# Attention sums: 32-by-32 block turns on VectorE and four accumulating products with WO in place of transposes on TensorE

## Chip, cores and metric

The kernel runs on all 8 cores of one Trainium2 chip, each core with its own share of the work and no exchange between them. The metric is the device time of the slowest core, in microseconds (us).

## What is computed

One layer on x of shape 2 x 1024 x 128, in float32: layer norm, then causal attention with 16 heads of width 8, and beside it a dense product in quantised fp8; both are added to x.

```python
xn = _layernorm(x, axis=-1)
Q, K, V = (heads(WQ), heads(WK), heads(WV))          # 16 heads, D_K = 8
score = jnp.einsum('bhqd,bhkd->bhqk', Q, K) / sqrt(D_K) + causal mask
score = jnp.exp(score - jnp.max(score, axis=-1, keepdims=True))
score = score / jnp.sum(score, axis=-1, keepdims=True)
out = jnp.einsum('bhqk,bhkd->bhqd', score, V).transpose(0, 2, 1, 3).reshape(B, S, E)
attention = out @ WO
dense = fp8_gemm(xn, kernel) + bias
return x + attention + dense
```

## The kernel before

Each core has 256 of the queries of one batch entry (`QT = 2` tiles of 128) and all 1024 keys. The 16 heads are worked in four groups of four (`NG = 4`, `J = 4`), called group 0 to 3 here. For a group the kernel makes three kinds of passes on TensorE, which a string, `ORDER`, lays out by hand; the other engines take their work in the same order.

- **A**: scores in query layout, only to find each query's maximum. There are ten A passes to a group, A0 to A9. Each writes one of a ring of three PSUM banks (`ps_a`), and VectorE reduces it (`take_max`, lines 580 and 584). A bank can be written again once its reader has freed it. Behind A9, five tiny VectorE operations (lines 593 to 603) cut the maximum into parts, and **T** on TensorE (`turn_max`, lines 771 and 779) turns them into rows; the turned bank is copied to `qz` (ScalarE, but VectorE for group 3).
- **S**: scores in key layout, five steps to a group (line 817, with a mask at 826). ScalarE takes the exponential of each step (line 496).
- **V**: the product of those exponentials with V (line 838), five steps to a group, accumulated in one PSUM bank, `ps_out`. Each head has 32 rows there: 8 of sums over V, one of the sum of the exponentials (V is stored with a column of ones), and the rest unused. Columns are the 256 queries.

S, V and the other operations are written below as S(3,1): group 3, step 1. When V(g,4) is done, ScalarE copies `ps_out` to `raw` (line 486; in two halves for the last group, line 489). Then comes **O**, `turn_out`: two float32 transposes on TensorE (line 795, or 791 for the last group), one for each query tile, so that queries lie on the partitions. VectorE inverts the sums (640, 652) and multiplies (643, 654) into `att`. When all four groups are in `att`, TensorE transposes it back (line 878), ScalarE copies it to `attT` (513), TensorE multiplies with WO (line 881), VectorE adds the rest (line 659) and SP stores the result.

O of group 0 stands between V(2,3) and V(2,4); O of groups 1 and 2 stand together behind V(3,0); O of group 3 follows the last V. The dense product D runs after T of group 3. VectorE's list is made from the same string: a reduction for each A, a copy for T, three or four operations for each O.

Of the kernel before, what the change touches and what calls it, by code (L numbers as in the profile page):

```python
# [18 lines left out]
fp32 = mybir.dt.float32  # L19
# [9 lines left out]
H = 16  # L29
# [8 lines left out]
J = 4  # L38
# [97 lines left out]
def plan():  # L136

    names = {"T": "turn", "S": "scores", "V": "values", "O": "turn out", "D": "dense", "x": "turn x", "p": "project", "v": "project v"}
# [9 lines left out]
UNITS = [op for op in PLAN if op[0] in ("A", "turn", "turn out", "dense")]  # L148
UNIT_AT = {unit: u for u, unit in enumerate(UNITS)}
# [3 lines left out]

def layer_kernel(nc, xk, xq, w_in, wf, s_in, s_k, bias, consts_in, bits_in, out):
    ctx = ExitStack()
    with ctx:
# [17 lines left out]
        rstd = sb("rstd", [128, NT], fp32)  # L174
        w_sb = sb("w_sb", [128, 4, D], fp32)
        xnT = sb("xnT", [128, COLS], fp32)
# [12 lines left out]
        max_parts = sb("max_parts", [128, NG, NS, HALF], bf16)  # L189
        raw = sb("raw", [128, NG, SQ], fp32)  # L190
        sums_inverse = sb("sums_inverse", [128, NG, QT, J], fp32)
        att = sb("att", [128, QT, H, DK], fp32)
        attT = sb("attT", [128, SQ], fp32)
        wf_sb = sb("wf_sb", [128, D], bf16)
# [67 lines left out]
        probs_free = sem("probs_free")  # L262
        out_free = sem("out_free")
        out_turned = sem("out_turned")
        sums_ready = sem("sums_ready")
        att_ready = sem("att_ready")
        att_turned = sem("att_turned")
        attT_ready = sem("attT_ready")
# [49 lines left out]
        def _(sp):  # L318
# [26 lines left out]
        def _(pool):  # L345
# [55 lines left out]
            take_low(2)  # L401

            pool.wait_ge(f_loaded, 64)
            pool.wait_ge(factors_ready, 3)
# [10 lines left out]
        def _(act):  # L415
            load_x(act, 1, xk[0])
            for n in range(2):
                act.dma_start(w_sb[:, 2 * n:2 * n + 2, :], w_in[:, 2 * n:2 * n + 2, :]).then_inc(w_loaded[n], 16)
            act.dma_start(bits[:], bits_in).then_inc(bits_loaded, 16)
# [81 lines left out]
            for op in PLAN:  # L501
                if op[0] == "scores":
                    exponentiate(op[1])
                elif op[0] == "turn" and op[1] in TURN_ON_ACT:
                    u = UNIT_AT[op]
                    act.wait_ge(bank_ready, u + 1)
                    write_queries(op[1], lambda to, bank: act.activation(to, bank, ACT.Copy), ps_a[:, u % A_RING, :]  # L507
                                  ).then_inc(max_rows, 1)
                elif op[0] == "values" and op[1] % NSTEP == NSTEP - 1:
                    take_out(op[1] // NSTEP)  # L510
            for t in range(QT):
                act.wait_ge(att_turned, t + 1)
                act.activation(attT[:, t * 128:(t + 1) * 128], ps_attT[:, t, :], ACT.Copy).then_inc(attT_ready, 1)

        @block.vector
        def _(dve):
# [87 lines left out]


            steps_left = []
            for u, unit in enumerate(UNITS):
                g = unit[1]
                bank = ps_a[:, u % A_RING, :]
# [4 lines left out]
                if unit[0] == "turn" and g in TURN_ON_ACT:  # L614
                    continue
                if unit == ("turn out", NG - 1):
                    continue
# [13 lines left out]
                elif unit[0] == "turn":  # L631
                    write_queries(g, dve.tensor_copy, bank).then_inc(max_rows, 1)
                elif unit[0] == "dense":
# [3 lines left out]
                else:  # L637

                    heads = bank[:, 0:SQ].rearrange("p (t j e) -> p t j e", t=QT, j=J)
                    dve.reciprocal(sums_inverse[:, g, :, :], heads[:, :, :, DK]).then_inc(sums_ready, 1)  # L640
                    dve.wait_ge(sums_ready, g + 1)
                    for t in range(QT):
                        last = dve.tensor_tensor(att[:, t, J * g:J * (g + 1), :], heads[:, t, :, 0:DK],
                                                 sums_inverse[:, g, t, :].unsqueeze(2).broadcast_to([128, J, DK]), ALU.mult)
                    last.then_inc(bank_free, 1)
                    if g == NG - 2:
                        dve.wait_ge(bias_added, 1)
                        dve.tensor_tensor(x_dense[:], xs[:, 0:QT, :], dense_bias[:], ALU.add).then_inc(x_added, 1)
            for t in range(QT):
                dve.wait_ge(out_turned, t + 1)  # L650
                heads = ps_a[:, (len(UNITS) - 1 + t) % A_RING, 0:128].rearrange("p (j e) -> p j e", j=J)
                dve.reciprocal(sums_inverse[:, NG - 1, t, :], heads[:, :, DK]).then_inc(sums_ready, 1)
                dve.wait_ge(sums_ready, NG + t)
                dve.tensor_tensor(att[:, t, J * (NG - 1):, :], heads[:, :, 0:DK],
                                  sums_inverse[:, NG - 1, t, :].unsqueeze(2).broadcast_to([128, J, DK]), ALU.mult).then_inc(att_ready, 1)
            dve.wait_ge(x_added, 1)
            for t in range(QT):
                dve.wait_ge(y_ready, t + 1)
                dve.tensor_tensor(y[:, t, :], ps_y[:, t, :], x_dense[:, t, :], ALU.add).then_inc(y_done, 1)

        @block.tensor
        def _(pe):
# [119 lines left out]

            def turn_out(g):

                u = UNIT_AT["turn out", g]
                wait_bank(u)
                if g == NG - 1:
                    wait_used(u + 1 - A_RING)
                    for t in range(QT):
                        pe.wait_ge(out_free, g + 1 + t)  # L790
                        pe.transpose(ps_a[:, (u + t) % A_RING, 0:128], raw[:, g, t * 128:(t + 1) * 128], const("eye")).then_inc(out_turned, 1)
                    return
                pe.wait_ge(out_free, g + 1)
# [59 lines left out]
            for op in PLAN:  # L853
# [8 lines left out]
                elif op[0] == "turn":  # L862
                    turn_max(op[1])
                elif op[0] == "dense":
                    dense_product()
                elif op[0] == "turn out":
                    turn_out(op[1])
                elif op[0] == "scores":
                    scores(op[1])
                else:  # L870
                    values(op[1])

            pe.wait_ge(probs_ready, NSTEP * NG)
            for t in range(QT):
                pe.wait_ge(att_ready, t + 1)
                pe.transpose(ps_attT[:, t, :], att[:, t, :, :].rearrange("p h d -> p (h d)"), const("eye")).then_inc(att_turned, 1)
            for t in range(QT):
# [68 lines left out]
```

## Time and profile before

| what | value |
|---|---|
| median of 3 runs (lowest to highest) | 61.08 us (60.88 to 61.17) |
| the profiled execution | 61.01 us, span of its slowest core (core 2) 59.5 us |
| spans of the 8 cores | 58.6 to 59.5 us |
| busy in core 2's span | TensorE 51.1 us, VectorE 38.4, ScalarE 32.6, GpSimd 28.6 |

All times below are from the start of core 2's span, unless another core is named. The span runs from the first to the last instruction of a core; the 1.5 us beyond it lie around the program. "PE" is TensorE's matmuls, "PEld" its weight loads, "DVE" VectorE, "ACT" ScalarE, "SPq" the issue of a DMA by SyncE. Matmul ends are modelled, so the starts are the firmer reading.

### The profile page before, as it was taken

Reading aid. Unit: us, or ns where it says so; the run is one execution under the profiler, and the core shown is the slowest. Engines: PE = TensorE matmul, PEld = TensorE weight load, DVE = VectorE, ACT = ScalarE, POOL = GpSimd, SP = SyncE. Lnnn points to the kernel's source line nnn. Section 1 sums busy time; section 2 is a strip of 40 time slices with the busy share of each in tenths; the row PEclk is TensorE's granted clock in tenths of the full one; section 3 lists DMA queues with packets and bytes.
Section 4 is the critical chain, followed back from the end, with each engine's and each line's share of the span. In section 5 each row is a group of like instructions: output and inputs, shape, how many; then the busy total and the mean of one; then the engine's idle time right before and its main releaser. Section 6 shows DMA issues by size and latency. Waiting matters only on the chain.

```text
span 59.5 us, 2454 instructions; the slowest of 8 cores (58.6 to 59.5 us)
## 1 busy us (share of the span) xinstructions
PE 51.1 (86%) x896; PEld 26.1 (44%) x896; DVE 38.4 (65%) x119; ACT 32.6 (55%) x50; POOL 28.6 (48%) x43
## 2 busy tenths in 40 slices
PE   0999888599998998989999899999979999993720
PEld 0333155232133766736455463465436555551410
DVE  1609595858929668799999499993955712612230
ACT  0090228646170943559944589486969469962300
POOL 4999130465707487778786888887000040000000
PEclk9999999999999999999999999999999999999985
DMA  0298632047572997000000000000000000000003
GB/s 0 52 288 101 213 63 52 4 98 185 140 203 61 248 256 154 0 11 0 0 11 0 6 0 11 0 0 11 0 0 11 0 0 6 11 0 0 0 0 88
DMA packets 4459, 3.40 MB, mean 57 GB/s; under 512 B 992, under 2 KB 4192, under 8 KB 4448
## 3 DMA queue, kind: packets, MB, share of 16 engines
q1 hardware_dynamic: 3008, 1.97, 13.5%
q10 hardware_dynamic: 1440, 1.28, 9.8%
q8 instruction: 7, 0.11, 0.9%
q14 instruction: 4, 0.03, 0.3%
HBM read 1.15 MB, written 0.13 MB: 22 GB/s over the span
## 4 chain that ended last, share of the span: by engine, by line
PE 53%; SPq 13%; DMA 11%; DVE 6%; issue 6%; ACT 5%; DVEq 0%; ACTq 0%
PE ps L838 17%; PE ps L817 11%; PE ps L751 10%; SPq L305 6%; SPq L299 6%; DMA kr<-parts 6%; DMA xs<-xq 5%; PE ps L759 2%; DVE stats L528 2%; DVE xn L290 2%; PE ps L697 2%; PE ps L771 2%; PE ps L795 2%; PE ps L826 2%; PE ps L881 1%
## 5 line engine op out<-in xcount | busy, mean ns | idle before, releaser
L584 DVE TENSOR_REDUCE half_max<-ps 128x1 f32<-128x512 f32 (+1 forms) x32 | 19.7, 651 | 4.8 <-PE ps L759 3.2
L496 ACT ACTIVATE probs<-ps 128x1024 f32<-128x1024 f32 (+1 forms) x20 | 18.2, 938 | 5.9 <-PE ps L826 5.8
L838 PE MATMUL ps<-probs,vr 128*32 128x256 f32 (+7 forms) x256 | 11.4, 293 | 0.1
L751 PE MATMUL ps<-kr,qt 64*32 64x512 bf16 (+3 forms) x144 | 8.0, 330 | 0.4 <-DMA kr<-parts 0.4
L751 PE MATMUL ps<-qk,q_first 64*32 64x512 f32 (+3 forms) x96 | 7.5, 490 | 0.9 <-DVE qk L563 0.7
L817 PE MATMUL ps<-qz,kr 64*128 64x256 bf16 (+7 forms) x128 | 7.4, 225 | 0.5 <-ACT qz L507 0.5
L666 PE MATMUL ps<-idle 128*128 128x512 bf16 x14 | 5.6, 581 | 1.6 <-DVE idle L517 1.6
L759 PE MATMUL ps<-bits 64*32 64x128 bf16 (+1 forms) x96 | 5.8, 234 | 0.3 <-issue 0.3
L838 PEld LDWEIGHTS ps<-probs,vr 128*32 128x32 f32 x256 | 4.8, 109 | 2.8 <-issue 1.4
L389 POOL TENSOR_TENSOR rest<-qk,parts 128x512 f32<-128x512 f32 (+1 forms) x3 | 3.0, 999 | 5.4 <-ACT parts L451 5.4
L817 PEld LDWEIGHTS ps<-qz,kr 64*128 64x128 bf16 x128 | 3.2, 94 | 5.2 <-issue 5.0
L580 DVE TENSOR_REDUCE half_max<-ps 128x2 f32<-128x256 f32 (+1 forms) x8 | 4.4, 555 | 1.2 <-PE ps L759 1.0
L751 PEld LDWEIGHTS ps<-kr,qt 64*32 64x32 bf16 x144 | 2.9, 89 | 3.9 <-issue 2.2
L826 PE MATMUL ps<-bits 64*128 64x128 bf16 (+1 forms) x40 | 4.2, 205 | 0.0
L751 PEld LDWEIGHTS ps<-qk,q_first 64*32 64x32 f32 x96 | 2.2, 105 | 4.2 <-issue 4.0
L666 PEld LDWEIGHTS ps<-idle 128*128 128x128 bf16 x14 | 1.9, 138 | 4.8 <-issue 4.8
L393 POOL TENSOR_TENSOR parts<-rest,parts 128x512 bf16<-128x512 f32 (+1 forms) x3 | 3.0, 994 | 1.9 <-ACT parts L451 1.9
L348 POOL MEMSET kr<- 128x4096 f32 x1 | 3.5, 3511 | 0.4 <-POOLq L885 0.4
L411 POOL TENSOR_TENSOR dense_bias<-dense,bias_sb 128x256 bf16<-128x256 bf16 x1 | 0.7, 667 | 5.9 <-DVE dense L635 5.9
L433 ACT ACTIVATE xnT<-ps 128x512 f32<-128x512 f32 (+1 forms) x3 | 1.6, 526 | 3.5 <-PE ps L676 3.5
L528 DVE BATCH_NORM_STATS2 stats<-xs 128x6 f32<-128x128 f32 x10 | 2.1, 276 | 1.8 <-DMA xs<-xq 1.8
L759 PEld LDWEIGHTS ps<-bits 64*32 64x32 bf16 x96 | 2.6, 92 | 1.3 <-issue 1.2
(89 smaller groups left out, 72.0 us busy)
## 6 DMA issues: line engine op xcount, KB each, us to landing
kr<-parts SPq DMA_DIRECT2D x8, 128.0 KB, 3.3
kr<-parts ACTq DMA_DIRECT2D x4, 128.0 KB, 3.3
xs<-xk ACTq DMA_DIRECT2D x1, 256.0 KB, 3.4
w_sb<-w_in ACTq DMA_DIRECT2D x2, 128.0 KB, 6.0
xs<-xk SPq DMA_DIRECT2D x1, 256.0 KB, 6.1
qt<-parts SPq DMA_DIRECT2D x4, 64.0 KB, 2.0
xs<-xq SPq DMA_DIRECT2D x1, 128.0 KB, 3.2
qt<-parts ACTq DMA_DIRECT2D x2, 64.0 KB, 3.1
```

The source lines that it names most:

```text
L299: eng.dma_start(qt[i:128:8, :, :].rearrange("p a t -> p (a t)"), parts[:, p, 0:SQ]).then_inc(q_loaded, 16)
L305: eng.dma_start(kr[i:128:8, n, :, :].rearrange("p a t -> p (a t)"), parts[:, p, CUTS[n + 1]]).then_inc(k_loaded[n], 16)
L348: pool.memset(kr[:].rearrange("p n a t -> p (n a t)").bitcast(fp32), BF16_ONES).then_inc(rows_set, 1)
L496: act.activation(probs[:, n % P_RING, :].rearrange("p (n c) -> p n c", n=J)[:, :, 0:used], ps_scores[:, n % S_RING, :, :].rearrange("p b ( ...
L580: return dve.tensor_reduce(flat[:, ends[0]:ends[1] + 1:ends[1] - ends[0]], bank[:, 0:2 * 128 * pieces[0][3]].rearrange("p (u k) -> p u k", ...
L584: last = dve.tensor_reduce(flat[:, at:at + 1], bank[:, col:col + 128 * tiles], AX.X, ALU.max, negate=True)
L666: pe.matmul(ps[:, 7, :], idle[:, 0:128], idle[:], start=True, stop=True)
L751: last = pe.matmul(bank[STRIP * n:STRIP * (n + 1), col:col + tiles * 128], queries, keys, start=(m == 0), stop=not masked and m == len(pie ...
L759: last = pe.matmul(diagonals if apart > 128 else diagonals.rearrange("p (u c) -> p u c", u=count), strip_eye[rows, 0:STRIP], mask[rows, :] ...
L817: pe.matmul(banks[:, h, at:at + width(t)], tile_keys(2 * g + a, t)[rows], qz[rows, 2 * g + a, STRIP * t:SQ], start=(at == 0), stop=False, ...
L826: last = pe.matmul(diagonals, mask[rows, :], strip_eye[rows, 0:2 * pieces * STRIP].rearrange("p (a u c) -> p a u c", a=2, u=pieces), start ...
L838: last = pe.matmul(ps_out[32 * j:32 * j + 32, STRIP * t:SQ], vr[:, t, VC * (J * g + j):VC * (J * g + j) + VW], probs[:, n % P_RING, at:at ...
```

## The change

The transposes on TensorE behind the sums over V go. Instead VectorE turns `raw` in blocks of 32 by 32 (each head's 32 rows by 32 queries), which puts a query on each partition of a block, its 8 sums and its divisor along the row. It inverts the divisor, multiplies, and turns the blocks back. What comes out, `attT`, is already in the layout that the product with WO takes as weights. For the last group the first turn reads PSUM directly, in two halves. Because a group's heads lie 32 rows apart, WO is spread to the same rows with zeros between (`wo_in`, prepared beside the other inputs), and the product becomes four, one for each group, that accumulate in PSUM. WO leaves the first weight loads and gets its own, on SP's queue behind the key loads. `divided` is filled with zeros once, on GpSimd. In the new `ORDER`, `F` is one of the four VectorE operations of groups 0 to 2, and `O` is now the product `output`.

```diff
 ORDER = (
-    "AAxAApAAAAAAvAAAvTAASAASAASAASVAAVVAASVTVAASAASAASVAAVSAAVST"
-    "VVAASASAASVSVTSDVSVOVSSVOOSVSVVVO"
+    "AAxAApAAAAAAvAAAvTAASAASAASAASVAAVVAASVTVAASAASAASVAAFFVSAFA"
+    "FVSTVVAASASAASVSVTSDFFFFVSVOVSSOVFFFFSVSVOVVO"
 )
...
-        ps_y, ps_attT = ps[:, 0:QT, 0:D], ps[:, QT:2 * QT, 0:128]
+        ps_y = [ps_a[:, (len(UNITS) + t) % A_RING, 0:D] for t in range(QT)]
...
             spread_keys(sp, 2, 1)
+            sp.dma_start(wo_sb[:], wo_in).then_inc(wo_loaded, 16)
...
+            pool.memset(divided[:].rearrange("p g s c -> p (g s c)"), 0.0).then_inc(divided_zero, 1)
             pool.wait_ge(f_loaded, 64)
...
-                if g < NG - 1:
-                    act.activation(raw[:, g, :], ps_out, ACT.Copy).then_inc(out_free, 1)
-                else:
-                    for t in range(QT):
-                        act.activation(raw[:, g, t * 128:(t + 1) * 128], ps_out[:, t * 128:(t + 1) * 128], ACT.Copy).then_inc(out_free, 1)
+                act.activation(raw[:, g, :], ps_out, ACT.Copy).then_inc(out_free, 1)
...
-            for t in range(QT):
-                act.wait_ge(att_turned, t + 1)
-                act.activation(attT[:, t * 128:(t + 1) * 128], ps_attT[:, t, :], ACT.Copy).then_inc(attT_ready, 1)
...
+            def turn_out(g, tile=None):
+                at = part_of(tile)
+                if tile is None:
+                    dve.wait_ge(out_free, g + 1)
+                    source = raw[:, g, :]
+                else:
+                    dve.wait_ge(probs_free, NSTEP * NG)
+                    source = ps_out[:, 32 * at.start:32 * at.stop]
+                dve.transpose(by_query[:, g, at, :].rearrange("p s c -> p (s c)"), source).then_inc(out_turned, 1)
+
+            def invert_sums(g, tile=None):
+                at = part_of(tile)
+                dve.wait_ge(out_turned, g + 1 + (tile or 0))
+                dve.reciprocal(sums_inverse[:, g, at], by_query[:, g, at, DK]).then_inc(sums_ready, 1)
+
+            def divide(g, tile=None):
+                at = part_of(tile)
+                dve.wait_ge(sums_ready, g + 1 + (tile or 0))
+                dve.wait_ge(divided_zero, 1)
+                dve.tensor_tensor(divided[:, g, at, 0:DK], by_query[:, g, at, 0:DK],
+                                  sums_inverse[:, g, at].unsqueeze(2).broadcast_to([128, at.stop - at.start, DK]), ALU.mult
+                                  ).then_inc(att_ready, 1)
+
+            def turn_back(g, tile=None):
+                at = part_of(tile)
+                dve.wait_ge(att_ready, g + 1 + (tile or 0))
+                dve.transpose(attT[:, g, 32 * at.start:32 * at.stop], divided[:, g, at, :].rearrange("p s c -> p (s c)")
+                              ).then_inc(attT_ready, 1)
...
+            for quarter in (turn_out, invert_sums, divide, turn_back):
+                for t in range(QT):
+                    quarter(NG - 1, t)
...
+            def output(g):
+
+                if g == 0:
+                    wait_bank(len(UNITS))
+                    wait_bank(len(UNITS) + 1)
+                    pe.wait_ge(wo_loaded, 16)
                 for t in range(QT):
-                    last = pe.transpose(ps_a[:, u % A_RING, t * 128:(t + 1) * 128], raw[:, g, t * 128:(t + 1) * 128], const("eye"))
-                last.then_inc(bank_ready, 1)
+                    pe.wait_ge(attT_ready, g + 1 + (t if g == NG - 1 else 0))
+                    last = pe.matmul(ps_y[t], attT[:, g, t * 128:(t + 1) * 128], wo_sb[:, g, :], start=(g == 0), stop=(g == NG - 1),
+                                     skip_group_check=True)
+                    if g == NG - 1:
+                        last.then_inc(y_ready, 1)
...
-            pe.wait_ge(probs_ready, NSTEP * NG)
-            for t in range(QT):
-                pe.wait_ge(att_ready, t + 1)
-                pe.transpose(ps_attT[:, t, :], att[:, t, :, :].rearrange("p h d -> p (h d)"), const("eye")).then_inc(att_turned, 1)
-            for t in range(QT):
-                pe.wait_ge(attT_ready, t + 1)
-                pe.matmul(ps_y[:, t, :], attT[:, t * 128:(t + 1) * 128], w_sb[:, 3, :], start=True, stop=True).then_inc(y_ready, 1)
```

**TensorE, the last group.** First the kernel before, from S(3,2) to its end (795 and 791 are transposes of `raw`, 838 is V, 817 and 826 are S, 878 turns `att` back, 881 is the product with WO).

```order
L838 MATMUL ps<-probs,vr 32x256 x4
L795 MATMUL ps<-consts,raw 128x128 x4
L817 MATMUL ps<-qz,kr 128x96 x4
...
L838 MATMUL ps<-probs,vr 32x64 x4
L838 MATMUL ps<-probs,vr 32x192 x4
L838 MATMUL ps<-probs,vr 32x96 x4
L838 MATMUL ps<-probs,vr 32x160 x4
L838 MATMUL ps<-probs,vr 32x128 x4
L791 MATMUL ps<-consts,raw 128x128 x2
L878 MATMUL ps<-consts,att 128x128 x2
L881 MATMUL ps<-w_sb,attT 128x128 x2
```

Now the same stretch of the changed kernel (858 is V, 837 and 846 are S, 813 is the new product with WO).

```order
L813 MATMUL ps<-wo_sb,attT 128x128 x2
L858 MATMUL ps<-probs,vr 32x256 x4
L837 MATMUL ps<-qz,kr 128x96 x4
...
L858 MATMUL ps<-probs,vr 32x64 x4
L858 MATMUL ps<-probs,vr 32x192 x4
L813 MATMUL ps<-wo_sb,attT 128x128 x2
L858 MATMUL ps<-probs,vr 32x96 x4
L858 MATMUL ps<-probs,vr 32x160 x4
L858 MATMUL ps<-probs,vr 32x128 x4
L813 MATMUL ps<-wo_sb,attT 128x128 x2
```

O of group 1 now stands ahead of V(3,0), O of group 2 between V(3,2) and V(3,3), and behind the last V one product is left where there were two rounds of transposes and a product.

**VectorE, the A passes of group 3.** In the kernel before, the reductions of A2 to A9 follow the last operation of group 2's maximum (line 603) with nothing between.

```order
L603 TENSOR_TENSOR max_parts<-max_rest,max_parts 128x8
L584 TENSOR_REDUCE half_max<-ps 128x1 x5
L580 TENSOR_REDUCE half_max<-ps 128x2 x2
L593 TENSOR_TENSOR neg_max<-half_max 128x8
```

In the changed kernel the four operations of group 0 stand between them (601 is the former 603, 582 and 578 the reductions).

```order
L601 TENSOR_TENSOR max_parts<-max_rest,max_parts 128x8
L617 STREAM_TRANSPOSE by_query<-raw 128x256
L622 RECIPROCAL sums_inverse<-by_query 128x8
L582 TENSOR_REDUCE half_max<-ps 128x1
L628 TENSOR_TENSOR divided<-by_query,sums_inverse 128x8x8
L582 TENSOR_REDUCE half_max<-ps 128x1
L635 STREAM_TRANSPOSE attT<-divided 128x256
L582 TENSOR_REDUCE half_max<-ps 128x1 x3
L578 TENSOR_REDUCE half_max<-ps 128x2 x2
L591 TENSOR_TENSOR neg_max<-half_max 128x8
```

Two of them stand ahead of A3's reduction, one between A3 and A4, one ahead of A5; the four of group 0 stood behind the dense product before.

**VectorE, the end.** Before, behind the last V (and TensorE's transposes):

```order
L648 TENSOR_TENSOR x_dense<-xs,dense_bias 128x256
L652 RECIPROCAL sums_inverse<-ps 128x4
L654 TENSOR_TENSOR att<-ps,sums_inverse 128x32
L652 RECIPROCAL sums_inverse<-ps 128x4
L654 TENSOR_TENSOR att<-ps,sums_inverse 128x32
L659 TENSOR_TENSOR y<-ps,x_dense 128x128 x2
```

And now, directly behind the last V:

```order
L674 TENSOR_TENSOR x_dense<-xs,dense_bias 128x256
L617 STREAM_TRANSPOSE by_query<-ps 128x128 x2
L622 RECIPROCAL sums_inverse<-by_query 128x4 x2
L628 TENSOR_TENSOR divided<-by_query,sums_inverse 128x4x8 x2
L635 STREAM_TRANSPOSE attT<-divided 128x128 x2
L681 TENSOR_TENSOR y<-ps,x_dense 128x128 x2
```

Four operations there have become eight, and the two ScalarE copies and four of TensorE's transposes between them are gone.

## Rows read from the trace of the kernel before

**Rows 1.** The chain that ended last, its end: start us, us, what.

```profile
52.20 1.45 PE ps L838 x40
...
53.73 0.29 ACT raw L489
...
54.16 0.32 PE ps L791
...
54.56 0.20 DVE sums_inverse L652
...
54.85 0.20 DVE att L654
...
55.19 0.30 PE ps L878
...
56.01 0.86 PE ps L881 x4
...
56.96 0.29 DVE y L659
```

**Rows 2.** Timeline, TensorE's weight loads around O: start us, us, [idle before].

```profile
48.21 0.20 PEld L795 LDWEIGHTS ps<-consts,raw 128*128 128x128 f32 x2 [0.25 <-issue]
48.58 0.16 PEld L838 LDWEIGHTS ps<-probs,vr 128*32 128x32 f32 x8 [0.17 <-issue]
...
49.19 0.21 PEld L817 LDWEIGHTS ps<-qz,kr 64*128 64x128 bf16 x8
...
49.74 0.19 PEld L838 LDWEIGHTS ps<-probs,vr 128*32 128x32 f32 x8 [0.26 <-issue]
50.34 0.42 PEld L795 LDWEIGHTS ps<-consts,raw 128*128 128x128 f32 x4 [0.41 <-issue]
50.92 0.20 PEld L817 LDWEIGHTS ps<-qz,kr 64*128 64x128 bf16 x8 [0.17 <-issue]
...
51.31 0.22 PEld L838 LDWEIGHTS ps<-probs,vr 128*32 128x32 f32 x16
```

**Rows 3.** Timeline of ScalarE, the last group.

```profile
49.13 0.38 ACT L486 ACTIVATE raw<-ps 128x256 f32<-128x256 f32 x1 [0.25 <-PE ps L838]
49.56 3.48 ACT L496 ACTIVATE probs<-ps 128x1024 f32<-128x1024 f32 x4
```

**Rows 4.** Timeline of TensorE, the V projection's four float32 products; last two from narrow windows.

```profile
23.22 1.16 PE L697 MATMUL ps<-w_sb,xnT 128*128 128x128 f32 x8
24.31 0.41 PE L771 MATMUL ps<-qt,bits 128*64 128x512 bf16 x2
...
23.77 0.50 PE L697 MATMUL ps<-w_sb,xnT 128*128 128x128 f32 x3
...
23.88 0.50 PE L697 MATMUL ps<-w_sb,xnT 128*128 128x128 f32 x3
```

**Rows 5.** VectorE's groups by shape: xcount, busy us, mean ns, idle before.

```profile
L584 DVE TENSOR_REDUCE half_max<-ps 128x1 f32<-128x512 f32 x24 | 15.9, 683 | 2.6 <-PE ps L751 1.4 <-PE ps L759 1.0
...
L659 DVE TENSOR_TENSOR y<-ps,x_dense 128x128 f32<-128x128 f32 x2 | 0.6, 292 | 1.2 <-PE ps L881 1.1
...
L648 DVE TENSOR_TENSOR x_dense<-xs,dense_bias 128x256 f32<-128x256 f32 x1 | 0.4, 415 | 0.0
```

**Rows 6.** Timeline, group 3's A3 to A7 on VectorE, A6's weight load.

```profile
39.05 1.28 DVE L584 TENSOR_REDUCE half_max<-ps 128x1 f32<-128x512 f32 x2
41.30 1.62 DVE L584 TENSOR_REDUCE half_max<-ps 128x1 f32<-128x384 f32 x3 [0.97 <-PE ps L759]
...
40.81 0.10 PEld L751 LDWEIGHTS ps<-kr,qt 64*32 64x32 bf16 x4
```

**Rows 7.** Timeline of core 1's VectorE, the same idle time.

```profile
41.57 1.62 DVE L584 TENSOR_REDUCE half_max<-ps 128x1 f32<-128x384 f32 x3 [1.21 <-PE ps L759]
```

**Rows 8.** Timeline: VectorE's dense product, SP's last key loads.

```profile
46.94 0.47 DVE L635 TENSOR_SCALAR dense<-ps,scale_both 128x256 bf16<-128x256 f32 x1
...
18.77 3.09 SPq L305 DMA_DIRECT2D kr<-parts  x3
```

More of the change, by code:

```diff
@@ L136, in plan @@
 def plan():
-    names = {"T": "turn", "S": "scores", "V": "values", "O": "turn out", "D": "dense", "x": "turn x", "p": "project", "v": "project v"}
+    names = {"T": "turn", "S": "scores", "V": "values", "O": "output", "F": "finish", "D": "dense", "x": "turn x", "p": "project", "v": "project v"}
     count, ops = {}, []
@@ L147, with layer_kernel @@
 PLAN = plan()
-UNITS = [op for op in PLAN if op[0] in ("A", "turn", "turn out", "dense")]
+UNITS = [op for op in PLAN if op[0] in ("A", "turn", "dense")]
 UNIT_AT = {unit: u for u, unit in enumerate(UNITS)}
 FREED = [sum(unit[0] != "turn" for unit in UNITS[:u + 1]) for u in range(len(UNITS))]
-def layer_kernel(nc, xk, xq, w_in, wf, s_in, s_k, bias, consts_in, bits_in, out):
+def layer_kernel(nc, xk, xq, w_in, wo_in, wf, s_in, s_k, bias, consts_in, bits_in, out):
     ctx = ExitStack()
@@ L189, in layer_kernel @@
         max_parts = sb("max_parts", [128, NG, NS, HALF], bf16)
[L190 to L193, printed above, removed]
+        raw = sb("raw", [128, NG - 1, SQ], fp32)
+        by_query = sb("by_query", [128, NG, NS, 32], fp32)
+        divided = sb("divided", [128, NG, NS, 32], fp32)
+        sums_inverse = sb("sums_inverse", [128, NG, NS], fp32)
+        attT = sb("attT", [128, NG, SQ], fp32)
         wf_sb = sb("wf_sb", [128, D], bf16)
@@ L416, in _ @@
             load_x(act, 1, xk[0])
-            for n in range(2):
-                act.dma_start(w_sb[:, 2 * n:2 * n + 2, :], w_in[:, 2 * n:2 * n + 2, :]).then_inc(w_loaded[n], 16)
+            act.dma_start(w_sb[:, 0:2, :], w_in[:, 0:2, :]).then_inc(w_loaded[0], 16)
+            act.dma_start(w_sb[:, 2:3, :], w_in[:, 2:3, :]).then_inc(w_loaded[1], 16)
             act.dma_start(bits[:], bits_in).then_inc(bits_loaded, 16)
@@ L603, in take_max_low, with part_of @@
                 dve.tensor_tensor(max_parts[:, g, :, MAX_ROWS[2]], max_rest[:, g, :], max_parts[:, g, :, MAX_ROWS[1]], ALU.subtract).then_inc(max_ready, 1)
-            steps_left = []
-            for u, unit in enumerate(UNITS):
-                g = unit[1]
+            def part_of(tile):
+                return slice(0, NS) if tile is None else slice(NS // QT * tile, NS // QT * (tile + 1))
+            def turn_out(g, tile=None):
[23 more added lines that the diff above has]
+                              ).then_inc(attT_ready, 1)
+            steps_left = []
+            for unit in PLAN:
+                if unit[0] == "finish":
+                    g, quarter = divmod(unit[1], 4)
+                    (turn_out, invert_sums, divide, turn_back)[quarter](g)
+                if unit not in UNIT_AT:
+                    continue
+                u, g = UNIT_AT[unit], unit[1]
                 bank = ps_a[:, u % A_RING, :]
@@ L632, in _ @@
                     write_queries(g, dve.tensor_copy, bank).then_inc(max_rows, 1)
-                elif unit[0] == "dense":
+                else:
                     dve.tensor_scalar(dense[:], bank[:, 0:QT * D].rearrange("p (t d) -> p t d", t=QT), scale_both[:, 0:1], None,
                                       ALU.mult).then_inc(bank_free, 1)
[L637 to L641, printed above, removed]
-                    for t in range(QT):
[L643 to L648, printed above, removed]
-            for t in range(QT):
[L650 to L655, printed above, removed]
+            dve.wait_ge(bias_added, 1)
+            dve.tensor_tensor(x_dense[:], xs[:, 0:QT, :], dense_bias[:], ALU.add).then_inc(x_added, 1)
+            for quarter in (turn_out, invert_sums, divide, turn_back):
+                for t in range(QT):
+                    quarter(NG - 1, t)
             dve.wait_ge(x_added, 1)
@@ L658, in _ @@
                 dve.wait_ge(y_ready, t + 1)
-                dve.tensor_tensor(y[:, t, :], ps_y[:, t, :], x_dense[:, t, :], ALU.add).then_inc(y_done, 1)
+                dve.tensor_tensor(y[:, t, :], ps_y[t], x_dense[:, t, :], ALU.add).then_inc(y_done, 1)
         @block.tensor
@@ L865, in _ @@
                     dense_product()
-                elif op[0] == "turn out":
-                    turn_out(op[1])
+                elif op[0] == "output":
+                    output(op[1])
                 elif op[0] == "scores":
                     scores(op[1])
-                else:
+                elif op[0] == "values":
                     values(op[1])
-            pe.wait_ge(probs_ready, NSTEP * NG)
-            for t in range(QT):
-                pe.wait_ge(att_ready, t + 1)
-                pe.transpose(ps_attT[:, t, :], att[:, t, :, :].rearrange("p h d -> p (h d)"), const("eye")).then_inc(att_turned, 1)
-            for t in range(QT):
-                pe.wait_ge(attT_ready, t + 1)
-                pe.matmul(ps_y[:, t, :], attT[:, t * 128:(t + 1) * 128], w_sb[:, 3, :], start=True, stop=True).then_inc(y_ready, 1)
 def build_program(inputs):
@@ L930 @@
     by_half = [np.asarray(w).reshape(D, PAIRS, 2, DK).transpose(0, 2, 3, 1).reshape(D, D) for w in (L0_attn_WQ, L0_attn_WK)]
-    weights = {"w_in": np.stack(by_half + [np.asarray(L0_attn_WV), np.asarray(L0_attn_WO)], axis=1), "wf": L0_ffn_kernel,
+    wo = np.zeros((J, 32, NG, D), np.float32)
+    wo[:, 0:DK] = np.asarray(L0_attn_WO).reshape(NG, J, DK, D).transpose(1, 2, 0, 3)
+    weights = {"w_in": np.stack(by_half + [np.asarray(L0_attn_WV)], axis=1), "wo_in": wo.reshape(128, NG, D), "wf": L0_ffn_kernel,
                "s_in": L0_ffn_input_scale, "s_k": L0_ffn_kernel_scale, "bias": L0_ffn_bias}
```

20 lines of the change are left out of this document (5 added, 15 removed).

## The prediction

> **What bounds the kernel now.** I began with the end of the chain that ended last, because the change rewrites it. The reader is to see there [rows 1] that the last V products run until 53.65 (52.20 + 1.45), and that the second addition into y starts at 56.96. Those 3.31 us are one chain without slack: copy to `raw`, transpose, reciprocal, product, transpose, copy to `attT`, product with WO. TensorE, ScalarE and VectorE pass it around, and every hand-over costs time in which no engine works: 0.14 from VectorE's product to TensorE (55.05 to 55.19), 0.09 from TensorE to VectorE (56.87 to 56.96).
>
> Next I asked what bounds the stretch before it, since the change puts other work there too. The weight loads [rows 2] show that TensorE goes from one pass straight to the next through group 3. The only gap that I find is ahead of V(3,0): from the load of S(3,2) at 49.19 to that of V(3,0) at 49.74 is 0.55, where the next S to V takes 0.39 (50.92 to 51.31), so some 0.15 is a wait. ScalarE's last four exponentials also run without a gap, from 49.56 to 53.04 [rows 3], so it is close behind; but the last V products of TensorE end 0.6 later, and V(3,4) alone takes only some 0.4 of it. TensorE's order bounds this stretch.
>
> Third, VectorE in the A passes of group 3, where the change puts four operations. It idles ahead of A5 for 0.97 on core 2 [rows 6] and 1.21 on core 1 [rows 7], waiting for TensorE. Everything else there is back to back.
>
> **The change, part by part.**
>
> *TensorE, groups 0 to 2: dearer.* The old O is two transposes. Between V passes one O takes 0.37 (48.21 to 48.58); the double O of groups 1 and 2 takes 0.58 (50.34 to 50.92) [rows 2]: together 0.95. The new O is two float32 products of 128 by 128 by 128. The V projections have this shape: four of them, in eight records, take 1.09 from the first start to the next operation (23.22 to 24.31), and in steady state their records start 0.11 apart (23.77, 23.88) [rows 4]. Two products have four records fewer: 1.09 - 4 x 0.11 = 0.65. Three separate O make 1.95, so TensorE has 1.95 - 0.95 = 1.00 more to do before the last V. Since O of group 1 now stands ahead of V(3,0), it fills the 0.15 of waiting there. I take +0.85. From below the price is half of the four projections, 0.545 each: 1.64 - 0.95 - 0.15 = +0.54. From above, nothing of the wait is recovered: +1.00.
>
> *VectorE, F of group 0.* Four operations come between reductions. No row shows a block turn. Its bounds are 0.415 for 256 columns, if a turn streams like an addition, and 0.683, the reduction of 512, if each column costs twice; for 128 columns 0.29 and 0.415 [rows 5]. I take the lower ones, as a turn moves one column in and one out, as an addition does. In steady state an operation starts about 0.08 before the one ahead of it ends (two reductions of 0.683 in 1.28, [rows 6]), and one that needs the result of the one ahead starts 0.09 after its end (reciprocal at 54.56, product at 54.85 with 0.20 between, [rows 1]). So F costs: turn 0.42 + 0.09, reciprocal and product about 0.11 each, since a reduction stands behind them, second turn 0.34: 1.07. The idle time ahead of A5 covers that on core 1 (1.21) and all but 0.1 on core 2 (0.97). What is late next is a bank: A4's reduction moves 0.73 back, from 40.33 (39.05 + 1.28) to 41.06 at its end, and A6, whose weights were loaded at 40.81 [rows 6], needs that bank. It becomes 0.1 to 0.3 late, and TensorE has no gap behind it until T. I take +0.15, from 0 to 0.3.
>
> *VectorE, F of groups 1 and 2: nothing.* F of group 1 starts behind the dense product, at 47.41 (46.94 + 0.47, [rows 8]). Its four operations wait for one another: 0.42 + 0.09 + 0.29 + 0.29 + 0.42 = 1.51, done at 48.9. TensorE needs it at O of group 1, behind S(3,2), some 0.4 past 49.19 plus what the first O adds: 49.9. The cover is 1.0; at the dearer turn 0.45 of it is left. Group 2's `raw` is ready at 49.51 [rows 3], or 49.8 with the first O's delay; F ends by 51.4, and O of group 2 comes at 52.8. If either cover were gone, TensorE would wait in front of V(3,0) or V(3,3), and every later pass with it.
>
> *The tail: shorter.* From the end of the last V, by the same hand-overs: first turn 0.09 to 0.38, second 0.30 to 0.59; reciprocals start at 0.51 and 0.69; products at 0.80 and 0.98; turns back 1.09 to 1.38 and 1.30 to 1.59; TensorE's first product at 1.52 (0.14 later). Its four records start within 0.45 of that, by the 0.65 above less the way out; add one record of about 0.3 and 0.09, and the second addition starts at 2.35. The old pair, with its wait for the second copy, took 0.86 + 0.09 [rows 1], which would give 2.47. I take 2.40 against 3.31: -0.91. With the dearer turns, each about 0.12 longer and the turns back later by the same again, it is 2.75: -0.55.
>
> A page on turns stands apart from this sum: the Trainium skill, "VectorE: DVE Perf Modes", section "The three transpose paths", gives 311 ns for a 128 by 128 bf16 turn by VectorE, in 32 by 32 blocks, and 390 ns for TensorE's. No row of this trace has VectorE's turn; TensorE's transposes start 0.11 to 0.18 apart here, far below 390 ns when they follow one another. An estimate by that page's 311 ns would make the tail some 0.05 longer than mine, 2.45.
>
> *The rest.* WO's own load, 256 KB, goes out behind SP's last three key loads (18.77 + 3.09 = 21.86, [rows 8]) and is first needed at 48.2, so 26 us cover it; the key loads are all ahead of it on that queue, and nothing on SP waits behind it until y. GpSimd's extra fill delays only the quantising of x, which is needed by the dense product at 46.9. The smaller first weight load could land sooner; I see nothing in the chain that waits for it. ScalarE loses four copies of the tail. All this I set at nothing.
>
> **Sum,** against the profiled execution (61.01, span 59.5 and 1.5 around it; the median of the runs is 61.08): +0.85 + 0.15 - 0.91 = +0.09, so 61.1 us. The gain in the tail is real and is spent again, because the product with WO, once done once behind everything, is done four times, three of them in a stretch that TensorE bounds, and each costs 0.28 more than the transposes that it replaces.
>
> **Rivals.**
>
> *ScalarE, not TensorE, paces group 3 (faster).* Then O's extra time falls into slack. What remains is that the first O delays V(2,4), so `raw` of group 2, and so the exponentials that follow it: +0.28. That gives 61.01 + 0.28 + 0.1 - 0.91 = 60.5. For it: ScalarE has no gap from 49.56 to 53.04 [rows 3]. Against it: TensorE has none either, and finishes later.
>
> *A block turn of float32 costs twice per column (slower).* It happens at every turn, and decides from about 0.1 per turn of 128 columns on. The turns of F grow to 0.68: F is 0.42 + 0.09 + ... = 1.6 instead of 1.07 (0.26 for each turn), the idle time ahead of A5 is overrun by 0.4 to 0.6, and A5 to A9, group 3's maximum and T come that much later. With the tail at -0.55: 61.01 + 0.85 + 0.5 - 0.55 = 61.8. For it: no row shows a turn, and the elements are four bytes wide. Against it: the float32 additions and reductions in [rows 5] all cost about 1 ns more per column ((415 - 292) / 128, (683 - 415) / 256), whatever they do.
>
> Here a page speaks: the Trainium skill, "VectorE: DVE Perf Modes", section "The TRN2 errata", says that each VectorE operation on SBUF pays a fixed latency, so many small ones are dear. The trace agrees: half the columns of an addition (0.415 to 0.292) save less than a third of its time.
>
> *VectorE's A passes are the bound with the cheap turn too (slower).* Group 3's maximum ends only just in time for T, so any delay of A5 to A9 goes through to the end. If the four operations with their waits cost 1.4 instead of 1.07, A5 is 0.2 to 0.4 late on every core: 61.01 + 0.85 + 0.4 - 0.91 = 61.35.
>
> **How the numbers follow.** A run of this kernel can be told from no change when it differs by over 0.5%, 0.3 us. I give the sum above 0.50, its own range 60.7 to 61.4 from the bounds of O (+0.54 to +1.00) and of A6 (0 to 0.3). ScalarE's pacing gets 0.22, the dear turn 0.15, the full A passes 0.13. Faster by over 0.3: nearly all of the first rival and a tenth of the sum's case, 0.27. Slower: all of the dear turn, half of the full A passes, and a fifth of the sum's case, 0.33. Within 0.5%: 0.40. The range for 8 in 10 takes in both sides: 60.3 to 61.8.
>
> **What would show it.** In the trace of the changed kernel: O's weight loads in the last group followed by the next pass about 0.65 later (0.55 to 0.7), the last V ending near 54.6 instead of 53.65, turns of about 0.42 and 0.3, about 1.0 less idle time ahead of A5, and the second addition 2.4 after the last V. ScalarE's pacing shows if the last V ends before 54.0 with O at 0.65; the dear turn shows in its own duration; the third rival in A5 starting without idle time and T late. I am wrong if O overlaps with the passes around it, or if the maxima have slack that I don't see.

## The result, and the profile after

The changed kernel takes 61.78 us (median of 10 executions, 61.33 to 62.71), the kernel before 61.07 (10 executions, 60.58 to 62.26) beside it: a ratio of 1.0112, 95% interval 1.0081 to 1.0142. That is 0.7 us slower, where I forecast 61.1, and just inside my range of 60.3 to 61.8. The profiled execution took 61.38 with a span of 59.8 on core 6, its slowest. Ratios, and the mean spans given below, leave out the executions in which a core or a die ran longer at a lower granted clock, as some of every kernel do; those of "products last, F late" rest on two of six executions on either chip.

The end of the chain, core 6 of the changed kernel (start us, us, what), answers to [rows 1]:

```profile
54.05 0.83 PE ps L858 x24
...
54.98 0.06 DVE by_query L617
...
56.07 0.32 DVE attT L635
...
56.52 0.47 PE ps L813 x2
...
57.31 0.29 DVE y L681
```

The last V products end at 54.88 and the second addition starts at 57.31: 2.43 where it was 3.31. The tail is shorter by what I forecast. But on the page's core it starts 1.2 later than before (54.88 for 53.65).

TensorE's weight loads around O, the same core, answer to [rows 2]:

```profile
48.66 0.52 PEld L813 LDWEIGHTS ps<-wo_sb,attT 128*128 128x128 f32 x4 [0.25 <-issue]
49.30 0.16 PEld L858 LDWEIGHTS ps<-probs,vr 128*32 128x32 f32 x8
...
50.34 0.52 PEld L813 LDWEIGHTS ps<-wo_sb,attT 128*128 128x128 f32 x4
50.98 0.16 PEld L858 LDWEIGHTS ps<-probs,vr 128*32 128x32 f32 x8
...
53.34 0.52 PEld L813 LDWEIGHTS ps<-wo_sb,attT 128*128 128x128 f32 x4 [0.30 <-issue]
53.98 0.59 PEld L858 LDWEIGHTS ps<-probs,vr 128*32 128x32 f32 x24
```

Each O holds TensorE for 0.64 (48.66 to 49.30, and so on), three times.

VectorE's new operations by shape, the same core (xcount, busy us, mean ns, idle before):

```profile
L635 DVE STREAM_TRANSPOSE attT<-divided 128x256 f32<-128x256 f32 x3 | 1.3, 442 | 0.2
L617 DVE STREAM_TRANSPOSE by_query<-raw 128x256 f32<-128x256 f32 x3 | 1.3, 440 | 0.9 <-ACT raw L491 0.9
...
L628 DVE TENSOR_TENSOR divided<-by_query,sums_inverse 128x64 f32<-128x64 f32 x3 | 0.7, 222 | 0.3 <-DVE sums_inverse L622 0.3
...
L617 DVE STREAM_TRANSPOSE by_query<-ps 128x128 f32<-128x128 f32 x2 | 0.5, 295 | 2.6 <-PE ps L858 2.6
L635 DVE STREAM_TRANSPOSE attT<-divided 128x128 f32<-128x128 f32 x2 | 0.5, 290 | 0.0
```

A block turn of float32 takes about as long as an addition of the same shape ([rows 5]: 415 and 292 ns), from PSUM as from SBUF.

Now the place that my prediction left out: VectorE between group 3's A passes and T, the same core, in its timeline. It answers to [rows 6].

```profile
41.25 0.43 DVE L635 STREAM_TRANSPOSE attT<-divided 128x256 f32<-128x256 f32 x1
41.76 1.62 DVE L582 TENSOR_REDUCE half_max<-ps 128x1 f32<-128x384 f32 x3
...
45.24 0.19 DVE L597 TENSOR_TENSOR max_parts<-neg_max,max_parts 128x8 bf16<-128x8 f32 x1
45.90 0.20 DVE L601 TENSOR_TENSOR max_parts<-max_rest,max_parts 128x8 bf16<-128x8 f32 x1 [0.47 <-DVE max_parts L597]
```

A5 has lost its idle time, as forecast. But between the last two operations of group 3's maximum VectorE stands still for 0.47, on every core. Both belong to the old code, and they wait only for the operation ahead of them. In the kernel before, the same pair stands so (core 2):

```profile
45.14 0.19 DVE L599 TENSOR_TENSOR max_parts<-neg_max,max_parts 128x8 bf16<-128x8 f32 x1
45.44 0.20 DVE L603 TENSOR_TENSOR max_parts<-max_rest,max_parts 128x8 bf16<-128x8 f32 x1
...
49.47 0.19 DVE L643 TENSOR_TENSOR att<-ps,sums_inverse 128x32 f32<-128x32 f32 x1 [0.21 <-issue]
```

There the gap is 0.11 (45.14 + 0.19 to 45.44), and a pause without a releaser stands later, at 49.47, where nothing hurries. T of group 3 waits for the paused operation, and everything behind T waits for T.

**Stage by stage.** To compare traces I cut every core's at three marks. Stage 1 runs from the first reduction of group 1's A passes to the start of the last reduction of group 3's; stage 2 from there to VectorE's cast of T of group 3 (`qz`); stage 3 from there to the start of the second addition into y. The table has the fastest core and the median of the eight for stage 1, the median for stage 2, and the fastest and slowest core for stage 3, in us.

| kernel | stage 1 | stage 2 | stage 3 |
|---|---|---|---|
| before | 19.86 / 20.11 | 2.52 | 10.63 / 10.98 |
| changed | 20.14 / 20.15 | 2.87 | 10.52 / 10.53 |
| before, nine waits more | 20.00 / 20.29 | 2.88 | 10.63 / 10.64 |
| before, one more load | 19.86 / 20.10 | 2.52 | 10.63 / 10.94 |
| changed, three waits fewer | 20.14 / 20.66 | 2.49 | 10.53 / 10.53 |
| changed, WO's load late | 20.14 / 20.16 | 2.87 | 10.52 / 10.84 |
| the same, three waits fewer | 20.14 / 20.44 | 2.49 | 10.52 / 10.53 |
| products last | 20.10 / 20.16 | 2.87 | 9.09 / 9.10 |
| products last (other chip) | 20.10 / 20.14 | 2.88 | 9.09 / 9.10 |
| products last, F late | 19.86 / 20.31 | 2.52 | 9.10 / 9.11 |
| the same (other chip) | 19.85 / 19.98 | 2.52 | 9.09 / 9.11 |
| the same, nine waits more | 19.94 / 20.22 | 2.88 | 9.09 / 9.10 |

From before to the changed kernel that is +0.04 by the medians (+0.28 on the fastest core) in stage 1, +0.35 in stage 2, and -0.11 in stage 3 on the cores that don't lose 0.3 there: +0.28 to +0.52 in all. One execution of each can't carry the whole 0.7: the two profiled ones differ by 0.37 only (61.01 and 61.38), and what lies ahead of stage 1 differs between the cores of one trace by more than that (22.82 to 23.64 before, 22.48 to 23.70 now).

### The profile page after: what moved, and what is told of

Read it like the earlier page. It is cut to its first block, busy times and chain, and to the rows that moved or that the text cites. A ratio compares the mean times of both kernels' runs of the same rounds, so it can differ in the third digit from the quotient of the medians.

```text
span 59.8 us, 2471 instructions; the slowest of 8 cores (58.5 to 59.8 us)
## 1 busy us (share of the span) xinstructions
PE 51.1 (85%) x898; PEld 26.3 (44%) x898; DVE 41.2 (69%) x126; ACT 31.5 (53%) x46; POOL 29.5 (49%) x44
## 4 chain that ended last, share of the span: by engine, by line
PE 63%; DVE 15%; issue 8%; DMA 6%; ACT 2%; DVEq 1%; ACTq 0%
PE ps L773 19%; PE ps L858 14%; PE ps L837 9%; DMA xs<-xq 6%; PE ps L813 4%; PE ps L719 4%; DVE half_max L582 3%; PE ps L698 2%; PE ps L781 2%; PE ps L801 2%; DVE stats L526 2%; DVE xn L294 2%; DVE half_max L578 2%; PE ps L793 2%; PE ps L712 2%
## 5 line engine op out<-in xcount | busy, mean ns | idle before, releaser
L813 PE MATMUL ps<-wo_sb,attT 128*128 128x128 f32 x16 | 2.8, 299 | 1.7 <-DVE attT L635 1.7
L813 PEld LDWEIGHTS ps<-wo_sb,attT 128*128 128x128 f32 x16 | 2.1, 190 | 2.6 <-issue 2.5
```

The lines of the kernel that those rows point to most:

```text
L813: last = pe.matmul(ps_y[t], attT[:, g, t * 128:(t + 1) * 128], wo_sb[:, g, :], start=(g == 0), stop=(g == NG - 1), skip_group_check=True)
```

## The experiments

They ran in three groups, each group on one chip beside the kernel before. Ratios are to it, with 95% intervals; 0.001 is 0.06 us. A mean span is that of the eight cores, averaged over a kernel's executions; the metric is the slowest core, but what falls on all cores alike must show in the mean span too.

**The pause: three waits fewer.** `join_max` waits in each group for a fill that is done once; the wait is left in group 0 alone.

```diff
-                dve.wait_ge(max_zero, 1)
+                if g == 0:
+                    dve.wait_ge(max_zero, 1)
```

> The changed kernel, with VectorE's wait for the zeroed max_parts only in group 0 (three satisfied waits fewer ahead of the last maximum). Theory: VectorE's instruction queue halts for about 0.37 us at a fixed place in its list (the 187th recorded instruction, in the changed kernel and in the one before), and in the changed kernel that is the last operation of group 3's maximum, on which T waits. With three instructions fewer the halt falls behind it, into a wait for T: the gap ahead of that operation returns from 0.47 to 0.10, the span gets 0.35 shorter, about 61.4. Rival: the gap belongs to that operation (its own wait), wherever it stands in the list: it stays 0.47 and the time stays 61.8.

The pause is 0.10 on every core (stage 2: 2.49). The ratio is 1.009 (1.0039 to 1.0141): no help in the time that can be told. Its profiled execution lost in stage 1 what it had won in stage 2. On six cores TensorE waits for keys early on; the longest such wait, on core 4, ends before stage 1 begins there (24.46). TensorE's timeline:

```profile
23.95 0.69 PE L774 MATMUL ps<-kr,qt 64*32 64x512 bf16 x12 [1.86 <-DMA kr<-parts]
```

A larger part of the loss is F's division. On five of these cores it takes 0.45 to 0.68, and their stage 1 takes 20.61 to 20.96; on the other three it takes 0.21 to 0.34, and stage 1 20.14 to 20.24. Cores 1 and 4 show it best: both start group 3's first reduction 13.36 into stage 1, the division takes 0.67 on core 1 and 0.21 on core 4, and stage 1 lasts 20.71 and 20.24. What the division meets is shown below, where another run has it again.

**The pause: nine waits more, in the kernel before.** They are satisfied at once, and stand at 4 us.

```diff
+            for _ in range(9):
+                dve.wait_ge(idle_set, 1)
```

> The kernel before, with nine satisfied waits more on VectorE behind its first memsets, where it idles for x anyway. Theory of the halt at a fixed place: the last operation of group 3's maximum moves to the place at which VectorE halted before behind the dense product; its gap grows from 0.10 to about 0.47 and the kernel gets 0.35 slower, 61.4. Rival (the gap belongs to the changed kernel's data or waits): gap 0.10, no change, 61.07.

The pause appears on every core (stage 2: 2.88). So its place follows VectorE's list of instructions; what the instruction computes or which kernel it is plays no part. The time didn't follow: 1.0001 (0.9966 to 1.0035), with a mean span of 59.21 for 59.18. One thing was better in this trace: stage 3 took no more than 10.64 on any core, where three cores of the kernel before need 10.94 to 10.98 (see the last section). I can't say that this is what paid for the pause.

**All products with WO at the end.** Only the order is edited: each O of groups 0 to 2 goes behind the last V.

```diff
-    "FVSTVVAASASAASVSVTSDFFFFVSVOVSSOVFFFFSVSVOVVO"
+    "FVSTVVAASASAASVSVTSDFFFFVSVVSSVFFFFSVSVVVOOOO"
```

> The changed kernel with all four products with WO behind the last V, where TensorE waits for VectorE's turns. Theory that TensorE's order bounds the last group and that the three early products cost it 0.64 each there: the last V ends about 1.4 earlier (1.9 less on TensorE, up to where ScalarE's exponentials pace it), three of the products vanish into the 1.6 us of TensorE's waiting, and the time is 60.3 to 60.6. Rival (ScalarE paces the last group anyway): the last V ends at most 0.6 earlier, 61.2 or more.

Stage 3 falls from 10.52 to 9.10, by 1.42, and the ratio is 0.9893 (0.9843 to 0.9944).

**The same, with F of group 0 behind the dense product.**

```diff
-    "AAxAApAAAAAAvAAAvTAASAASAASAASVAAVVAASVTVAASAASAASVAAFFVSAFA"
-    "FVSTVVAASASAASVSVTSDFFFFVSVOVSSOVFFFFSVSVOVVO"
+    "AAxAApAAAAAAvAAAvTAASAASAASAASVAAVVAASVTVAASAASAASVAAVSAA"
+    "VSTVVAASASAASVSVTSDFFFFFFFFVSVVSSVFFFFSVSVVVOOOO"
```

> As the run with the products last, and VectorE's four operations of group 0 behind the dense product too, so that nothing stands between group 3's reductions. The list ahead of group 3's maximum is as long as before, so the halt leaves it as well. Theory: the A passes get back 0.2 (four operations that fill the idle time to the brim and free A4's bank late) and the halt's 0.37: 0.5 to 0.6 faster than the run with the products last, 59.8 to 60.1. Rival (the A passes have slack that the four operations used, the halt is no cause): equal to that run within 0.2.

0.9758 (0.9714 to 0.9803): faster than both kernels, and 0.0135 (0.8 us) below products last, where I expected 0.5 to 0.6. Where the products lie is seen in TensorE's timeline; first that of the changed kernel, core 6, its end:

```profile
53.98 0.86 PE L858 MATMUL ps<-probs,vr 128*32 128x96 f32 x24
56.52 0.68 PE L813 MATMUL ps<-wo_sb,attT 128*128 128x128 f32 x4 [1.68 <-DVE attT L635]
```

And the same stretch of this order, core 6:

```profile
51.23 1.53 PE L858 MATMUL ps<-probs,vr 128*32 128x64 f32 x40
52.84 2.28 PE L813 MATMUL ps<-wo_sb,attT 128*128 128x128 f32 x16
```

The first pair of lines shows TensorE waiting 1.68 in the tail for VectorE to turn, divide and turn back. In the second the six products of groups 0 to 2 run in that time, and the last pair comes no later.

**What the one profile doesn't show: the changed kernel again, and WO's load.** The stages gave +0.3 to +0.5, the time +0.7. The wait for keys above made WO's load a suspect, which I had set at nothing. The first run is the changed kernel itself, unedited.

> The changed kernel itself, unedited, so that the next two stand beside it on one chip. By the trace compared stage by stage it should be about 0.2 us slower than before (ratio 1.003): 0.1 in the A passes, 0.37 from the halt ahead of group 3's last maximum operation, -0.25 from there to the end. By the timing of it so far it should be 0.7 slower (1.011). If 1.003 comes out, the 1.011 was the chip's; if 1.011, something costs 0.5 that the one profiled execution doesn't show, and the key loads are the suspect: in other profiled runs TensorE waits for them 0.3 to 1.9 us at about 22.5, on some cores and not on others.

1.012 (1.0063 to 1.0177), so the 1.0112 holds. The mean span says +0.54 (58.88 before, 59.42 now). (Its profiled execution was disturbed, three cores over 180 us, and isn't read.)

```diff
+            sp.wait_ge(k_loaded[0], 16 * TERMS)
+            sp.wait_ge(k_loaded[1], 16 * TERMS)
             sp.dma_start(wo_sb[:], wo_in).then_inc(wo_loaded, 16)
```

> The changed kernel with WO's load held on SP until all twelve key loads have landed; WO is still there 20 us before its first use. Theory of the load: WO's 256 KB go out at 22, while the last key loads are still in flight, and take bandwidth from them, on this core or on one that is behind; then this kernel is 0.4 to 0.6 us faster than the unedited one and TensorE's wait for keys at 22.5 is gone or no longer than in the kernel before (0.4 at most). Rival (the load is hidden, as the prediction had it): the same time as the unedited one within 0.2, and waits for keys up to 1 us as often as without the edit.

1.0109 (1.0049 to 1.0169): no change from 1.012. Its mirror image is the kernel before with one load more, of the same size and at the same place:

```diff
             spread_keys(sp, 2, 1)
+            sp.dma_start(extra[:], w_in).then_inc(extra_loaded, 16)
```

> The kernel before with one more load of 256 KB into a tile that nothing reads, issued where the change issues WO's: behind SP's last key load. Theory of the load: 0.4 to 0.6 us slower than before (ratio 1.007 to 1.010). Rival (the load is hidden): within 0.2 us, ratio 0.997 to 1.003.

0.9991 (0.9953 to 1.0029). The load costs nothing that can be told, both ways (by the second interval from 0.3 us less to 0.2 more); my suspicion was wrong and the prediction's term stands. The waits for keys come and go from execution to execution: three cores of the kernel before have one too, of 0.29 to 0.40.

**The pause, once more, with WO's load late.** Both edits together.

> As the one before it, and VectorE's three satisfied waits taken out, which moves its halt off group 3's last maximum operation. Theory of the halt: the pause ahead of that operation is 0.10 on every core instead of 0.47, T and all behind it come 0.37 earlier, and the time is 0.3 to 0.4 below that of the kernel with WO's load late alone. Rival (the halt is paid elsewhere anyway, or the time hangs on a core where it doesn't matter): the pause goes and the time stays within 0.15.

The pause is gone on every core, and the ratio is 1.0049 (1.0012 to 1.0087), 0.0060 below the kernel that differs by the three waits alone: 0.37 us, as forecast, but with intervals that overlap; the mean span falls by 0.45 (59.57 to 59.12). Stage 1 shows that the pause is not the whole loss: its median is 20.44, for 20.11 in the kernel before. On three cores F's division takes 0.67. One of them is core 5; VectorE's timeline:

```profile
40.55 0.67 DVE L631 TENSOR_TENSOR divided<-by_query,sums_inverse 128x64 f32<-128x64 f32 x1
```

GpSimd's timeline on the same core:

```profile
40.49 0.65 POOL L386 TENSOR_TENSOR f_c<-f_c,f_small 128x256 f32<-128x256 f32 x1
```

GpSimd's operation, part of quantising x, starts 0.06 earlier and ends at 41.14; the division ends at 41.22. On seven cores of the changed kernel the division meets a cast of GpSimd's in the same way and takes 0.33 or 0.34; where no operation of GpSimd runs as it starts, as with F late, it takes 0.21 to 0.23. The long meeting comes only on cores that start group 3 late (13.36 or more into stage 1, for 13.10), though not on all of these, and the one trace of the changed kernel has none of them (13.22 at most).

**The pause in the best order.** The best order again on another chip, then with the nine waits, then with F of group 0 back in the A passes, where the order itself brings the pause.

> The order with all four products at the end and F of group 0 behind the dense product, as it ran before, on another chip: ratio to the kernel before 0.970 to 0.982, a pause of 0.10 ahead of group 3's last maximum operation, 9.1 from the cast of T to the second addition. It is the base for the next two.

> The same with nine satisfied waits ahead of VectorE's work, at 4 us, where it has nothing else to do; they stand for the four operations and five waits of F of group 0 that the order moved behind. Theory of the halt (it falls at a place in VectorE's list of instructions, and costs where it falls): the pause is 0.47 again on every core, and the time 0.3 to 0.4 above that of the base, with nothing else changed. Rival (the halt of this length is made up elsewhere, by ScalarE's pace behind T): the pause is there and the time stays within 0.15.

> All four products at the end, with F of group 0 where the change has it, in the A passes of group 3. Its pause is 0.47 like that of the kernel with nine waits, so what is left between these two is the price of F of group 0 in the A passes alone. By the prediction's step: 0.15 (0 to 0.3) slower than with nine waits. Rival (VectorE is full there, or its division collides with GpSimd's work, which made one division take 0.67 instead of 0.21 on three cores of one run): 0.4 or more.

The ratios are 0.971 (0.965 to 0.9769), 0.9773 (0.972 to 0.9827) and 0.9847 (0.9791 to 0.9903). The nine waits bring the pause back. VectorE's timeline on core 3 without them:

```profile
44.62 0.20 DVE L601 TENSOR_TENSOR max_parts<-max_rest,max_parts 128x8 bf16<-128x8 f32 x1
```

And on core 3 with them:

```profile
44.35 0.20 DVE L603 TENSOR_TENSOR max_parts<-max_rest,max_parts 128x8 bf16<-128x8 f32 x1 [0.47 <-DVE max_parts L599]
```

The ratio rises by 0.0063, 0.38 us, but the mean span by 0.09 only (57.36 to 57.45). The nine waits also lengthen group 1's passes by 0.1 on nearly every core (5.97 to 6.08), so they move more than this one pause. That makes four pairs that differ by the pause: 0.0063, 0.0060, 0.0001 (the kernel before) and 0.0022 (the changed kernel, 1.0112 and 1.009). Their mean is 0.0037, give or take 0.0032 when the intervals are combined as independent: 0.23 us, from 0.03 to 0.42, where the traces have 0.35 to 0.38 in each pair. By the mean spans three of the pairs give 0.09, 0.45 and 0.03; the fourth ran on two chips. F in the A passes adds another 0.0074 (0.45 us) by the times and 0.42 by the mean spans (57.45 to 57.87), nearer to the rival's 0.4 than to my 0.15, where the stages of these two traces show nothing by the median (20.22 and 20.14) and 0.16 on the fastest core. The intervals of the ratios overlap, so by the times its price lies between 0 and 0.9.

## Why the range held and a step failed

The sum was +0.85 (TensorE) + 0.15 (A passes) - 0.91 (tail) = +0.09; measured is +0.7. That 61.78 lies in the range is luck in part: its upper end, 61.8, came from the dear turn, which didn't happen. "Within 0.5%" had the largest chance, 0.40; what came was "slower", at 0.33. (The sum's own range should have begun at 60.6: 61.01 + 0.54 - 0.91.)

- *O on TensorE:* 0.64 for my 0.65. From the cast of T to the end of the last V it is 7.32 on core 2 before (46.33 to 53.65) and 8.09 on core 6 now (46.79 to 54.88): +0.77 for +0.85. Right, and products last shows it from the other side: taken out of the stretch that TensorE bounds, they give 1.42 back.
- *The turns:* 0.44 for my 0.42, 0.29 and 0.295 for my 0.29. Right; the dear turn, at 0.68, is out.
- *The tail:* 2.43 for 2.40. Right.
- *F in the A passes:* +0.04 (median) to +0.28 (fastest core) in stage 1 for my +0.15, so inside its bounds of 0 to 0.3 in this trace. But the bounds left out GpSimd: they took the division at its length alone, and it takes 0.34 on most cores and up to 0.68 where the two engines meet, which made group 3's last reduction 0.47 later on core 1 than on core 4 in the run with three waits fewer. In the best order the term came to 0.45 by the times and 0.42 by the mean spans, so it was probably too small; no trace shows all of that.
- *F of groups 1 and 2, and WO's load:* nothing, as set. The second was doubted and then borne out, by moving the load and by adding one to the kernel before.
- *The step that failed* is "The rest. ... All this I set at nothing", and under it the assumption that old operations keep their gaps. I counted what F's operations last and not that they, with their waits, move all that stands behind them on VectorE's list. A pause of some 0.37 (0.47 for 0.10), like the one that stood off the path at 49.47, now falls on group 3's maximum, and stage 2 grows by 0.35. With the pause gone the ratio was 1.0049 (+0.3, from 0.07 to 0.53), and +0.09 is within that. F's division on the cores where it takes 0.67 is in this +0.3 too.

Of the rivals, ScalarE's pacing is out: the last V ends at 54.88, not before 54.0. The full A passes showed their sign in part, with A5 starting without idle time and T late, but T is late by the pause: stage 2 grew, more than stage 1. On the cores with a division of 0.67 in other runs, stage 1 grew more.

What stays open: the stages add up to +0.28 by the medians, the time to +0.7. Most of that gap lies in which executions were profiled, as these differ by 0.37 and not by 0.7. Over many executions the gap is smaller: the fastest core of an execution had a mean span of 58.25 in the kernel before and 58.84 in the changed one beside it, +0.59, against +0.52 for the fastest cores by the stages. And the nine waits brought the pause into the kernel before without its price in the time. So the pause is shown in every trace, by adding it and by taking it away; its price in the time is known only as 0.03 to 0.42, the mean spans disagree about it from pair to pair, and what causes it wasn't tried. A candidate for the rest is F's division on cores that come late: it cost 0.47 there, but how often the changed kernel has it isn't shown.

## What to carry to other kernels

Work that is taken off the tail's chain must not be put into a stretch that its engine bounds; look for the place where that engine waits, which here was the tail itself (1.68 of TensorE's time), and the change becomes a gain of 2.4 to 2.9%. After inserting operations, compare the gaps between the old ones on the critical path, not only the durations of the new ones. And before moving an operation with two SBUF inputs on VectorE into another stretch, look at what GpSimd does there.

## What the runs showed of the hardware

- VectorE has a pause that no wait in the program or the trace explains, tied to the position in its list: 0.47 between two small operations in place of 0.10. Nine more satisfied waits, or three fewer, move it onto an operation or off it, on all eight cores alike.
- F's division, an operation of VectorE with two inputs in SBUF, lasts until a running GpSimd operation has ended: 0.67 instead of 0.21. In the six traces with F of group 0 in the A passes it takes over 0.25 on 35 of 48 cores, and each time it ends 0.08 after the GpSimd operation that ran when it started. The Trainium skill, "SBUF — State Buffer", section "SBUF: two separate sides", says that the two engines share one pair of ports, that whichever starts first holds it for its whole instruction, and that for VectorE two SBUF inputs against a GpSimd operation that reads SBUF is such a case. The trace agrees.
- In the kernel before, TensorE's clock falls in the tail on some cores. In windows of 2 us (length, then busy us of PE, PEld, DVE, ACT and POOL with counts, the granted clock, DMA share, GB/s), core 7:

```profile
53.00:55.00 2.00, 0.81 (x7) 0.46 (x4) 0.66 (x4) 0.45 (x3) 0.00 (x0) 1.00 0.00 0
55.00:57.00 2.00, 1.44 (x5) 0.99 (x5) 0.58 (x2) 0.55 (x2) 0.00 (x0) 0.62 0.00 0
```

And core 0:

```profile
55.00:57.00 2.00, 0.91 (x5) 0.59 (x4) 0.58 (x2) 0.32 (x2) 0.00 (x0) 1.00 0.00 0
```

On core 7 the mean clock of 55 to 57 is 0.62, so part of it ran at 1.2 GHz instead of 2.4, and its four records of the product with WO take 1.16 where core 0's take 0.85. That is the 0.3 by which stage 3 differs between cores there. How busy TensorE was just before doesn't set the cores apart: 0.81 of the 2 us before on core 7 and 1.07 on core 3, where the clock falls too (0.53), but 0.90 and 1.01 on cores 1 and 0, where it stays at 1.00. No core of the changed kernel loses the 0.3 in its trace; with WO's load late core 4 does (10.84, clock 0.64 in 56 to 58).
